# Later layers: value products inside the second projection quarter, routed score's maximum behind them, weights for z at the end of VectorE's step

## The edit

In TensorE's step the logits and the value products move into the middle of the second projection quarter, the routed score goes behind that quarter, and the wait for aoT moves behind the first transposes of the probabilities. In VectorE's step the scaled routed score and its maximum move behind the head normalization and the router's maximum; the reciprocal of the routed sum and the weights for z move to the end of the step. Apart from that, at the kernel's start, half of the small loads go out on ScalarE's queue, the first tiles of x go first, and the projection weights come in 13 pieces between the context loads.

```diff
@@ SyncE
-            for dst, src in LOADS:
+            sp.dma_start(xres[:, 0:4, :], x_d[:, 0:4, :]).then_inc(x_in, 16)
+            for dst, src in LOADS[0::2]:
                 sp.dma_start(dst, src).then_inc(loads, 16)
-            sp.dma_start(xres[:, 0:4, :], x_d[:, 0:4, :]).then_inc(x_in, 16)
...
-            for e3, w in enumerate((q_proj, k_proj, v_proj)):
-                sp.dma_start(wqkv[:, :, e3, :], w.rearrange("e c h -> c e h")).then_inc(w32_in, 16)
-            sp.dma_start(wo32, o_proj.rearrange("e h c -> h e c")).then_inc(w32_in, 16)
...
-            for k in range(LATE):
-                for j in range(2):
-                    load_ctx(None, 2 * k + 2 + j)
+            PIECES = [(wqkv[:, e:e + 4, t, :], w.rearrange("e c h -> c e h")[:, e:e + 4])
+                      for e in range(0, E1, 4) for t, w in enumerate((q_proj, k_proj, v_proj))]
+            PIECES.append((wo32, o_proj.rearrange("e h c -> h e c")))
+            for i in range(2 * LATE):
+                load_ctx(None, i + 2)
+                for dst, src in PIECES[2 * i:2 * i + 2]:
+                    sp.dma_start(dst, src).then_inc(w32_in, 16)
@@ VectorE
-                dve.wait_ge(w32_in, 64)
+                dve.wait_ge(w32_in, 208)
...
-                if has(-1 - E_LAG):
-
-                    after(dve, sc_p, m)
-                    after(dve, pr_e, m - 1)
-                    dve.scalar_tensor_tensor(sc[:, :], psT[:, 2 * P:3 * P], float(DM) ** -0.5, causal[:, :], ALU.mult, ALU.add)
-                    dve.drain()
-                    dve.tensor_reduce(scmax[:, :], sc[:, :], AX.X, ALU.max, negate=True).then_inc(sc_m, 1)
                 if has(0):
                     after(dve, av, T + n + 1)
...
-                if has(-1 - E_LAG):
-                    after(dve, pr_e, m)
-                    dve.reciprocal(screc[:, :], scsum[:, :])
                 if has(0):
                     dve.scalar_tensor_tensor(x3, osb[:, :, :].rearrange("p h d -> p (h d)"), tg[:, 1:2], x3, ALU.mult, ALU.add)
                 if has(-1):
                     dve.max(mx8[:, :], lgr[:, :])
                     dve.tensor_scalar(relu[:, :], lgr[:, :], 0.0, None, ALU.max)
                     dve.tensor_scalar(active[:, :], lgr[:, :], 0.0, None, ALU.is_gt)
-                dve.drain()
                 if has(-1 - E_LAG):
-                    after(dve, z_s, 4 * m - 8)
-                    dve.tensor_scalar(rwz[:, (off - 1 - E_LAG) % 2, :], tile(rw, k, off - 1 - E_LAG), screc[:, 0:1], z_scale[:, 0:1],
-                                      ALU.mult, ALU.mult).then_inc(rwz_s, 1)
+
+                    after(dve, sc_p, m)
+                    after(dve, pr_e, m - 1)
+                    dve.scalar_tensor_tensor(sc[:, :], psT[:, 2 * P:3 * P], float(DM) ** -0.5, causal[:, :], ALU.mult, ALU.add)
+                dve.drain()
+                if has(-1 - E_LAG):
+                    dve.tensor_reduce(scmax[:, :], sc[:, :], AX.X, ALU.max, negate=True).then_inc(sc_m, 1)
...
                 dve.drain()
+                if has(-1 - E_LAG):
+                    after(dve, pr_e, m)
+                    dve.reciprocal(screc[:, :], scsum[:, :])
                 if has(-1):
                     dve.reciprocal(grec[:, :], gsum[:, :])
...
                 dve.drain()
+                if has(-1 - E_LAG):
+                    after(dve, z_s, 4 * m - 8)
+                    dve.tensor_scalar(rwz[:, (off - 1 - E_LAG) % 2, :], tile(rw, k, off - 1 - E_LAG), screc[:, 0:1], z_scale[:, 0:1],
+                                      ALU.mult, ALU.mult).then_inc(rwz_s, 1)
@@ ScalarE
+            for dst, src in LOADS[1::2]:
+                act.dma_start(dst, src).then_inc(loads, 16)
             act.wait_ge(loads, 16 * len(LOADS))
@@ TensorE
-            def project(i, buffer, c):
+            def project(i, buffer, c, some=range(4)):
...
-                for e in range(4 * c, 4 * c + 4):
+                for e in (4 * c + e4 for e4 in some):
...
-                after(pe, ao_lo, upto(m - 1, T))
                 if has(0):
                     turn_probs(T + n, off % 2, 0)
 
+                after(pe, ao_lo, upto(m - 1, T))
...
-                    project(m, b, 1)
-                if has(-1 - E_LAG):
-                    after(pe, qkT_s, m)
-                    pe.matmul(psT[:, 2 * P:3 * P], qkT[:, 0:P], qkT[:, P:2 * P], start=True, stop=True).then_inc(sc_p, 1)
+                    project(m, b, 1, range(2))
...
                     value_products(off % 2)
+                if has(-E_LAG):
+                    project(m, b, 1, range(2, 4))
+                if has(-1 - E_LAG):
+                    after(pe, qkT_s, m)
+                    pe.matmul(psT[:, 2 * P:3 * P], qkT[:, 0:P], qkT[:, P:2 * P], start=True, stop=True).then_inc(sc_p, 1)
```

## What the kernel has to compute

```python
x = x + tanh(g_xattn[0]) * L0_xattn(layernorm(x), ctx, ctx)   # 16 heads, width 8
x = x + tanh(g_ffn[0])   * L0_ffn(layernorm(x))               # 8 experts, top 2, layer norm behind
x = x + tanh(g_xattn[1]) * L1_xattn(layernorm(x), ctx, ctx)   # no projections, band mask |i-j| <= 4
x = x + tanh(g_ffn[1])   * L1_ffn(layernorm(x))

# L1_ffn: rw = gating(h), 16 weights per token
q = einsum('btc,ech,bte->bth', h, q_proj, rw)                 # k, v alike
attn = softmax(mask(q @ k.T / sqrt(128)))                     # causal
out = einsum('bth,ehc,bte->btc', attn @ v, o_proj, rw)
```

## The kernel as it stood

| what | value |
|---|---|
| profiled execution, its span | 2009.47 us, 2007.6 us |
| busy over the span: PE, DVE, ACT, POOL | 84%, 71%, 58%, 51% |
| 1000 to 1300 us: PE, DVE, ACT, POOL busy | 294.12, 244.62, 203.44, 208.81 us |
| granted clock, 1000 to 1960 us | 1.00 |
| PE idle before L1439, the part ended by DVE aoT L1217 | 17.5 us of 32.2 |
| first small load issued, last small load issued | 6.23 us, 14.49 us |
| first ScalarE activation, behind the last small load | 18.98 us |
| issue of q_proj, k_proj, v_proj, o_proj on SyncE's queue | 9.14, 2.29, 2.28, 2.28 us |

### Its profile

One profiled execution on the slowest core, in us unless ns is written; L12 is line 12 of the kernel. 1 busy time (PEld: TensorE's weight loads), 2 busy tenths in 40 slices (PEclk: granted clock), 3 DMA queues, 4 the chain that ended last, 5 costly groups with the idle time before them and its releaser, 6 DMA issues.

```text
span 2007.6 us, 53196 instructions
## 1 busy us (share of the span) xinstructions
PE 1696.0 (84%) x15277; PEld 1307.1 (65%) x15277; DVE 1422.8 (71%) x4591; ACT 1165.6 (58%) x3374; POOL 1014.8 (51%) x1504
## 2 busy tenths in 40 slices
PE   3976999980028887689999999999999999999996
PEld 2875888870017776566766777776767776677763
DVE  2787888866891112678888888888888888888762
ACT  2866888860003332346666666666676666666754
POOL 3222333330004443526667776676766677666564
PEclk9997999985558998589999999999999999999999
DMA  5000000000005463111011111011110011110000
GB/s 184 14 20 16 21 22 25 22 23 11 11 13 68 91 81 54 34 21 23 19 20 24 24 24 23 17 23 24 24 24 20 19 24 24 24 21 18 13 5 7
DMA packets 91187, 58.81 MB, mean 29 GB/s; under 512 B 16768, under 2 KB 82688, under 8 KB 91136
## 3 DMA queue, kind: packets, MB, share of 16 engines
q1 hardware_dynamic: 84480, 44.57, 7.6%
q0 software_dynamic: 6656, 13.64, 6.7%
HBM read 44.28 MB, written 13.89 MB: 29 GB/s over the span
## 4 chain that ended last, share of the span: by engine, by line
PE 52%; DVE 16%; ACT 13%; issue 7%; DVEq 4%; DMA 3%; POOL 2%; SPq 1%; ACTq 0%; POOLq 0%
PE psP L1605 13%; PE psO L1447 11%; ACT arena L1339 9%; PE psR L1439 7%; DVE xsT L1095 4%; PE psS L1567 3%; PE psS L1679 3%; PE psS L1431 2%; ACT pT L1236 2%; DVEq L1198 2%; DVE arena L937 2%; PE psR L1577 2%; DMA rows_in<-h_rows,token 2%; PE psO L1577 2%; PE psP L1500 1%
## 5 line engine op out<-in xcount | busy, mean ns | idle before, releaser
L1605 PE MATMUL psP<-w,xsT 128*128 128x384 f16 x3072 | 542.0, 327 | 2.3 <-DVE aoT L1217 1.1
L1605 PEld LDWEIGHTS psP<-w,xsT 128*128 128x128 f16 x3072 | 298.1, 98 | 187.2 <-issue 2.1
L713 POOL TENSOR_TENSOR arena<-arena 128x512 f32<-128x512 f32 x192 | 339.4, 1768 | 35.4 <-POOL arena L713 20.8
L1339 ACT ACTIVATE arena<-psS,rwz 128x128 f32<-128x128 f32 x1024 | 278.8, 402 | 70.3 <-PE psS L1679 64.3
L1447 PE MATMUL psO<-vx,pT 128*64 128x18 f32 x4096 | 241.6, 215 | 1.2 <-ACT pT L1236 1.2
L1447 PEld LDWEIGHTS psO<-vx,pT 128*64 128x64 f32 x4096 | 228.7, 141 | 5.1 <-issue 1.5
L1236 ACT COPY pT<-psR 128x512 f32<-128x512 f32 x256 | 151.8, 593 | 137.2 <-PE psR L1439 136.8
L659 POOL DMA_INDIRECT rows_in<-h_rows,token x80 | 75.7, 946 | 242.2 <-DVE token L1054 144.3
L1439 PE MATMUL psR<-ident,es 128*128 128x128 f32 x1024 | 170.8, 291 | 32.2 <-DVE aoT L1217 17.5
L777 DVE TENSOR_REDUCE mx<-psS 128x16 f32<-128x1024 f32 x128 | 156.8, 1225 | 35.0 <-issue 15.5
L1679 PE MATMUL psS<-wo,aoT 128*128 128x512 f16 x768 | 178.5, 383 | 0.9 <-DVE aoT L1217 0.9
(11 more groups left out here) (300 smaller groups left out, 3277.9 us busy)
## 6 DMA issues: line engine op xcount, KB each, us to landing
ctok<-in_ctx_dram SPq DMA_DIRECT2D x128, 64.0 KB, 1.8
vdup<-in_ctx_dram SPq DMA_DIRECT2D x128, 64.0 KB, 3.0
expert_rows<-rows_out SPq DMA_DIRECT2D x40, 128.0 KB, 1.9
h_rows<-hres SPq DMA_DIRECT2D x32, 128.0 KB, 1.8
arena<-in_L_ffn_W_dram SPq DMA_DIRECT2D x16, 256.0 KB, 4.1
out_dram<-result SPq DMA_DIRECT2D x64, 64.0 KB, 2.3
fetched<-expert_rows,fetch_row POOLq DMA_INDIRECT x128, 3.6
rows_in<-h_rows,token POOLq DMA_INDIRECT x80, 4.1
```

The source lines that it names most:

```text
L713: pool.tensor_tensor(z[:, 0:4, :], z[:, 0:4, :], z[:, 4 * c:4 * c + 4, :], ALU.add).then_inc(z_half, 1)
L1339: w = act.activation(z[:, e, :], psS[:, c, (e % 4) * DM:(e % 4 + 1) * DM], ACT.Copy, scale=rwz[:, off % 2, e:e + 1])
L1605: w = pe.matmul(psP[:, 0:3 * DM], xsT[:, buffer, x_part, e, :], w16[:, w_part, e, :], start=(e == 0 and part == 0), stop=(e == E1 - 1 and ...
```

## On the chip

Slower: a run takes 4.0% more time than it did.

The changed kernel takes 2087.58 us (median of 4 runs, 2084.22 to 2088.13) against 2006.43 us: a ratio of 1.040, 95% interval 1.0381 to 1.0419. The direction was forecast; the loss is 81 us where 14 were predicted, and the time lies outside the range.

What follows compares the result with a forecast made beforehand. TensorE looked like the later layers' bound (294 of 300 us busy), with a longer loop through ScalarE after the change; 2006 + 21 (loop) - 5 (start) gave about 2021 us, forecast 2020, range 1982 to 2045.

Steps and rivals of the forecast that it cites:

- The direction: Whole kernel: slower given chance 0.59, faster 0.27, within 0.3% 0.14.
- The loop through ScalarE: Later layers, one L1095 end to the next: 17.98 us against 17.65, 0.33 longer, 21 us over 64 steps.
- late maximum: ScalarE's routed-score exponential needs a maximum now computed behind heads, residual and router's maximum; an idle stretch absorbs some delay.
- late weighted outputs: TensorE, later layers: would wait for ScalarE's weighted outputs before its last share transposes; no separate size given.
- the sum's first link: VectorE, end of L1095 to L777: 2.18 us plus an estimated 0.2 for two instructions moved to the end.
- the five other links: Rest of the loop: to reciprocal 5.83 us, sc 1.4, pr 0.67, first weighted output 0.45, end of L1095 7.25.
- TensorE's gap: Later layers: probability transposes wait for VectorE's low half of aoT; the change removes this, worth about 17.5 us.
- The start: Kernel's start: small loads on two queues, x first, projection weights no longer blocking context loads; a gain of 5 us.

## Review

### Why the prediction had the direction and not the size

**The main cause.** Half to two thirds of the loss in the step comes from VectorE's merge of the experts' rows meeting GpSimd's sum of the weighted outputs. The merge is two instructions with both tensors in SBUF, the on-chip memory of the tiles, and none in PSUM, where TensorE writes; with a GpSimd addition of 128x512 running, they last until it ends. In the changed kernel they take 0.84 and 0.99 us in the mean instead of 0.37 and 0.40, 1.06 us a step, where the step of the later layers grew by 1.42 us. With GpSimd's additions cut to 128x8 the changed kernel fell from a ratio of 1.040 to 1.0091, 62 us of the 92 that it lost against the start of the change alone, and the merge to 0.35 and 0.34 us; up to 16 of the 62 us may be a gain of the weighing of the shares, which also met the additions before the change. With only the start of the change and the weights for z at the end of VectorE's step the kernel took 2056.9 us against 1997.4 with the start alone; with the additions cut as well, 2003.3 us. So the shift of the merge by some tenths of a microsecond, past the start of the sum, costs far more than the two instructions by themselves.

**The loop through ScalarE.** The prediction said that the exponential of the routed score, behind the late maximum, delays the weighted outputs, ScalarE's xsT copies, VectorE's xsT and so the next step, by 0.33 us. The path was right and its size near: with the additions cut to 128x8 the step is 18.18 us where the sum said 17.98, and the kernel is 30 us slower than with the start alone where 21 were forecast. ScalarE's wait for the maximum grew from 1.7 to 3.9 us a step, and TensorE did wait for the late weighted outputs, as forecast (34.2 us in 900 us, 1.5 before). Link by link, in one step of the changed kernel: from the maxima to the reciprocal 5.83 us (forecast 5.83), on to the scaled score 1.47 (1.4), to the exponential 0.81 (0.67), to the first weighted output 0.40 (0.45), to the end of xsT 7.42 (7.25, which had been worked out with the mean step; it is 7.44 in the mean of the kernel before). With the exponential put behind eight of the outputs the kernel took 2045.6 us, 44 us less than the change by the ratios, while GpSimd's additions still held the merge (1.97 us a step). These 44 us and the 62 of the meeting add up to more than the 92 lost, so the two effects overlap and are not shares of one sum.

**The step that failed** is the sum's first link: from the end of xsT to the next maxima, "2.18 us plus 0.2 for the two instructions moved to the end". It measures 3.33 and 4.20 us in alternate steps, 3.75 in the mean over 1000 to 1900 us, which is 1.37 us more than summed; the five other links together measure 15.71 us in the mean where the sum has 15.60. With the additions cut to 128x8 the first link is 2.49 and 2.74 us in two steps. The prediction took VectorE's durations as fixed and asked only what each engine waits for. Time in which an instruction is held is no wait in this profile, it is a longer instruction; and the trace of before showed such a stretch already, in a GpSimd addition of 3.11 us, beside others of 1.27, while VectorE weighed the shares:

```profile
1307.03 1.27 POOL L713 TENSOR_TENSOR arena<-arena 128x512 f32<-128x512 f32 x1 [0.18 <-POOL arena L713]
...
1307.73 2.71 DVE L1089 TENSOR_TENSOR arena<-hres,rw 128x2048 f32 x1
...
1308.46 3.11 POOL L713 TENSOR_TENSOR arena<-arena 128x512 f32<-128x512 f32 x1 [0.17 <-POOL arena L713]
```

Two delays feed the shift. Both lie between the merge and hn, the normalized tile that GpSimd copies ahead of its sum: the two late instructions, and VectorE's wait for ScalarE's xsT. The sum keeps to its 5.9 us after hn. With the late weights alone and the additions cut, the second merge starts 5.76 us after hn instead of 5.07, 0.28 us of it behind xsT and 0.41 us a wait for it; in the changed kernel the wait is 1.3 us.

**TensorE's gap.** The prediction said that the probability transposes would no longer wait for aoT, worth 17.5 us. They do not wait, and nothing is won: the aoT instruction stands behind the first merge, so the context transposes, which come behind the wait for it in TensorE's new order, stand still for 27.2 us in 900 us, and the band products for another 18.8 us until VectorE's xsT. With the additions cut, the first of these falls to 4.8 us and the second stays (20.0 us), so ScalarE's loop alone would probably also have kept the gap's worth from showing; that was not run.

**The start.** Forecast 5 us, measured about 12 (1997.4 us with the start alone, ratio 0.9941). The term was an unsupported round number; the first loop's end was 10.9 us earlier in the trace. The prediction's sum, 2006 + 21 - 5, is 2022 and not 2021; nothing hangs on that.

**What stays open.** How much of the remaining 30 us is the late maximum and how much the two late instructions' own time was not separated in the changed kernel; with the start and the additions cut to 128x8, the latter cost 8 us. The small additions were not put into the kernel with the start alone, so how much they give without any shift of the merge is not shown. TensorE's new order was not tried by itself; 59 of the 92 us came without it, with the late weights alone, and its share of the rest is not shown.

### What to carry to other kernels

Before moving VectorE instructions, look up which of them have both tensors in SBUF and what GpSimd runs at that time: here a margin of 0.45 us ahead of a GpSimd addition of 1.27 us, once it was lost, went with a loss of 59 us over 64 steps, 0.9 us a step. An instruction that has grown in the trace after a change, with no wait ahead of it, is a sign of this, and its end just behind the other engine's end is a second; the proof is a run in which the other instruction is made short. A move that frees one such meeting can make the next one: when the merge was put ahead of xsT, the weighing of the shares met the additions instead and took 3.11 us for 2.53.

### What was not expected of the hardware

Two engines held each other, each way. VectorE's merge of 0.34 us lasted 1.62 us beside GpSimd's addition in the run with the start and the late weights alone, and GpSimd's last small addition of 0.46 us took 2.28 us while VectorE's weighing of 2.70 us ran. The Trainium skill (SBUF — State Buffer, "Who interferes with whom") states that issue order decides who blocks; the second case agrees by its recorded starts, the first does not. The second one, in the changed kernel's timeline:

```profile
1312.03 2.70 DVE L1091 TENSOR_TENSOR arena<-hres,rw 128x2048 f32 x1
...
1312.76 2.28 POOL L721 TENSOR_TENSOR zsum<-arena 128x128 f32<-128x128 f32 x1 [0.18 <-POOL arena L718]
```

So a recorded start does not always tell who is held: with the start and the late weights alone, the second merge is recorded 0.20 us ahead of the addition (1408.19 and 1408.39) and still was the one that was held. Why, no run here shows.
